# A graph layer on one NeuronCore: the one-hot's row of numbers read from PSUM in place of SBUF

## The chip, the core and the metric

The kernel runs on one core of one Trainium2 chip. The time is device microseconds of that core, from the start to the end of one execution. The changed kernel is measured beside the kernel before on the same chip.

## What is computed

One message-passing layer over a graph of 12,500 nodes and 212,500 directed edges, sorted by destination, with 128 features, in float32:

```
msg      = relu(concat(x[src], edge_attr) @ W_msg + b_msg)      # one row per edge
mean_msg = segment_sum(msg, dst) / max(count(dst), 1)           # one row per node
h        = concat(x, mean_msg) @ W_upd + b_upd
h        = layernorm(h) * gamma + beta
out      = layernorm(x + relu(h + x))
```

## The kernel before

**Tiles and blocks.** The edges are cut into 104 blocks (`NB`) of 2048 edges. A block is four groups (`s` = 0 to 3) of four tiles of 128 edges. The product of `x` with the upper half of `W_msg`, bias included, is made once for all nodes in a first stage of some 65 us and written to DRAM as `y_rows`. From then on a message is `relu(y_rows[src] + edge_attr @ W_msg_lower)`.

**GpSimd (POOL)** fetches the rows `y_rows[src]` with indirect DMAs (line 564), one per tile of 128 edges, into `rows`, a ring of eight groups. It issues 1467 of them, one after the other. From block 6 on a block has 14 of them; the other two tiles of its last group come as columns that VectorE and ScalarE copy inside SBUF (`copy_columns`, lines 1053 and 462). Before the gathers of a group POOL waits until VectorE has added the group that held the same ring slot two blocks earlier (line 574).

**VectorE (DVE)** works in the order of `run_block`: the one-hot of the block (`make_onehot`, line 923), then for each group the add of the edge product in PSUM and the gathered rows in SBUF (line 1093), with column copies between. In block b it also does three steps of the update of earlier node tiles: `third` after s = 1, `second` after s = 2, and `roll` (line 1057), the zeroing of segments (line 930) and `fourth` (line 1021) after s = 3. The one-hot of the next block follows `fourth` directly.

**The one-hot** compares, for the block's 16 tiles, 48 numbers 0 to 47 (`WINDOW`) with the relative destination of each edge: one `tensor_tensor` of 128 x 768 with `is_equal`. Both inputs lie in SBUF: `iota_f[:, 0:48]`, repeated for each tile, and `dst_rel`, repeated along the 48 numbers. The output `onehot` is in SBUF too, with two halves for even and odd blocks.

**TensorE (PE)** makes the edge products of a group (line 663; line 665 with columns) into PSUM banks 0 to 2 and, two groups behind, adds up the messages of a group with the one-hot (lines 688 and 692) in banks 4 to 7. In block b, after the sums at s = 1, comes `update_tile(b-3)` (lines 701 to 703), which writes `own`, `summed` and `counted` into columns 0 to 256 of bank 3 (`PRODUCTS`). Before the sums at s = 2 it waits for the one-hot of block b (line 770). Bank 3 is read by VectorE alone, in `second`, and once early on by line 1123.

**ScalarE (ACT)** does the relu (line 491), its share of the column copies, the square roots and the copies of finished segments. **SyncE (SP)** loads edges and node tiles and stores results.

Of the kernel before, what the change touches and what calls it, by code (L numbers as in the profile page):

```python
# [29 lines left out]
P = 128  # L30
TILES = 16
# [4 lines left out]
LAG = 2  # L36
# [9 lines left out]
BANK = 512  # L46
COLUMN_TILES = (2, 2)
MOST_TILES = max(COLUMN_TILES)
# [11 lines left out]
PRODUCTS = 3  # L60
# [5 lines left out]
F32 = mybir.dt.float32  # L66
# [7 lines left out]
def sizes(n_nodes, n_edges):  # L74


    blocks = -(-n_edges // (2 * BLOCK)) * 2
    node_tile = min(P, n_nodes // blocks)
    tiles = -(-n_nodes // node_tile)
    per_pass = WIDE * YRING  # L80
    columns = -(-(n_nodes + P) // per_pass) * per_pass
    window = -(-(3 * GROUP * P * n_nodes) // (2 * n_edges) // 16) * 16
    return blocks, node_tile, tiles, columns, max(16, min(window, P))


def graph_layer(nc, xT, x_rows, edgesT, src_tiles, dst_tiles, dst_rows, w_msg, b_msg, w_upd, b_upd, gamma, beta,
                out, n_nodes, n_edges):
    NB, NT, NTILES, COLS, WINDOW = sizes(n_nodes, n_edges)
    F = w_msg.shape[1]
# [4 lines left out]
    NS = NB * GROUPS  # L94
    SEG = NT + WINDOW
    assert all(ACT_FIRST[half] + sum(map(sum, ACT_CHUNKS[half])) == COLUMNS for half in range(2))
    assert 2 * SEG <= BANK and 2 * F + 1 <= 2 * SEG
    assert NB % 2 == 0 and LISTED % 2 == 0 and LISTED >= 6 and ZRING <= PRODUCTS
    NWIDE = COLS // WIDE
    YGROUPS = COLS // WIDE  # L100
# [6 lines left out]
    with ExitStack() as ctx:  # L107
        def sb(name, shape, dt=F32):
            return ctx.enter_context(nc.sbuf_tensor(name, shape, dt))

        def sem(name):
            return ctx.enter_context(nc.semaphore(name))
# [12 lines left out]
        iota_i = sb("iota_i", [P, WIDE], I32)  # L125
        iota_f = sb("iota_f", [P, WIDE])
# [36 lines left out]
        wide_dst = sb("wide_dst", [P, TILES])  # L163
        dst_row = sb("dst_row", [P, BLOCK], I32)

        x_all = acc[:, 0, :]
        x_bytes = acc[:, :, :].rearrange("p a n -> p (a n)").bitcast(U8)
        spare = [0]
# [13 lines left out]
        seg_last = carve(REST * 2 * SEG).rearrange("p (t a n) -> p t a n", t=REST, a=2)  # L182
        y_out = acc[:, 1, COLS - STAGED:COLS].rearrange("p (k n) -> p k n", k=YRING)
        dst_f = msg[:, :, :].rearrange("p a b -> p (a b)")[0:NB, 0:BLOCK].rearrange("p (g e) -> p g e", g=GROUPS)
        wide_onehot = dst_row[:, :].bitcast(F32).rearrange("p (k n) -> p k n", k=GROUP)
        last = dst_row[:, :].bitcast(F32)
        RF = REST * F
# [11 lines left out]
        early_turned += early_rows[-1:]  # L199


        banks = ctx.enter_context(nc.psum_tensor("banks", [P, 8, 512], F32))
        zp = banks[:, 0:4, :]
        sums = banks[:, 4:6, :]
        hp = banks[:, 6:8, :]
# [23 lines left out]
        last_copied = sem("last_copied")  # L229
        roll_done = sem("roll_done")  # L230
        places_in = sem("places_in")
        column_f_made = sem("column_f_made")
        columns_turned = sem("columns_turned")
        columns_made = sem("columns_made")
# [12 lines left out]
        onehot_ready = sem("onehot_ready")  # L247
# [11 lines left out]
        h_ready = sem("h_ready")  # L259
# [50 lines left out]
        def has_columns(b):  # L310
            return LISTED <= b <= LAST_COLUMNS

        def column_blocks(b):
            return (b - LISTED) // 2 + 1
# [314 lines left out]
        def _(pe):  # L629
# [24 lines left out]
            def edge_products(s, bank, edges, early=None, turned=None, column_tiles=0):  # L654


                for j in range(GROUP):
                    tile = GROUP * s + j
                    x_cols = early_turned[early][:, j * P:(j + 1) * P] if early is not None else None
                    if turned is not None and tile >= TILES - column_tiles:  # L660
                        x_cols = turned[:, (tile - FIRST_COLUMN_TILE) * P:(tile - FIRST_COLUMN_TILE + 1) * P]
                    z = zp[:, bank, j * F:(j + 1) * F]
                    last = pe.matmul(z, edges[:, tile * P:(tile + 1) * P], wm[:, 1, :], start=True, stop=x_cols is None)  # L663
                    if x_cols is not None:
                        last = pe.matmul(z, x_cols, wm[:, 0, :], start=False, stop=True)  # L665
                return last
# [12 lines left out]
            def load_places(first, groups):  # L679

                return register_values(mybir.EngineType.PE, places[0:1, bass.ds(SUM_LAG + first, groups)],
                                       0, (SEGMENTS - 1) * BANK + NT - 1)

            def sum_group(group, s, half, place):

                pe.wait_ge(relu_done, group + 1)
                for j in range(GROUP):
                    pe.matmul(seg_places[:, bass.ds(place, WINDOW)], msg[:, s, j * F:(j + 1) * F],  # L688
                              onehot[:, half, GROUP * s + j, :], start=False, stop=(j == GROUP - 1), skip_group_check=True)
                for j in range(GROUP):  # L690

                    last = pe.matmul(seg_places[0:COUNTED, bass.ds(place + SEG, WINDOW)], ones[:, 0:COUNTED],  # L692
                                     onehot[:, half, GROUP * s + j, :].bitcast(BF16)[:, 1::2],
                                     start=False, stop=(j == GROUP - 1), skip_group_check=True)
                last.then_inc(sums_ready, 1)
# [10 lines left out]
            def update_tile(t):  # L706
                pe.wait_ge(node_in[t % 2], 32 * (t // 2 + 1))
                if t == 0:
                    pe.wait_ge(consts_in, 16 * 4)
                else:  # L710

                    pe.wait_ge(second_step, SECOND * t)
                update(t, products_of(PRODUCTS), lambda _: xT_buf[:, t % 2, :],
                       lambda _: seg_sums[:, t % 2, 0, 0:NT], lambda _: seg_sums[:, t % 2, 1, 0:NT])
# [34 lines left out]
            def run_block(b):  # L749
                half = b % 2  # L750
                early = b < EARLY_BLOCKS
                block_places = load_places(GROUPS * b - SUM_LAG, GROUPS)
                for s in range(GROUPS):
                    group = GROUPS * b + s
                    if s == 0:
                        pe.wait_ge(edges_in[half], 16 * (b // 2 + 1))

                    pe.wait_ge(added[(group - ZRING) % RING], (group - ZRING) // RING + 1)
                    if early:
                        pe.wait_ge(turned_back, group + 1)  # L760
                    turned = None
                    if has_columns(b) and s == GROUPS - 1:

                        pe.wait_ge(dve_columns[half], DVE_PARTS[half] * column_blocks(b))
                        pe.wait_ge(act_columns[half], ACT_PARTS[half] * column_blocks(b))
                        turned = turned_x[:, half, :]
                    edge_products(s, group % ZRING, edge_buf[:, half, :], early=group if early else None,
                                  turned=turned, column_tiles=COLUMN_TILES[half]).then_inc(z_ready, 1)
                    if s == SUM_LAG:
                        pe.wait_ge(onehot_ready, b + 1)  # L770

                        pe.wait_ge(seg_zeroed, max(SEGMENTS, b + SEGMENTS - 2))
                    sum_group(group - SUM_LAG, (s - SUM_LAG) % GROUPS, half if s >= SUM_LAG else 1 - half, block_places[s])
                    if s == 1 and b >= LAG + 1:
                        update_tile(b - LAG - 1)

            for b in range(1, FIRST):
                run_block(b)
# [8 lines left out]
            for b in range(FIRST, NB):  # L787
                run_block(b)
# [35 lines left out]
        def _(dve):  # L824
            step = [0]

            def prepared(ins):

                step[0] += 1
                ins.then_inc(prep, 1)  # L830
                dve.wait_ge(prep, step[0])
# [9 lines left out]

            dve.wait_ge(const_made, CONSTS)
            prepared(dve.tensor_copy(iota_f[:, :], iota_i[:, :]))
            prepared(dve.tensor_copy(done_f[:, :], done_nodes[:, :]))
            dve.tensor_scalar(ident[:, :], ident_i, 0.0, None, ALU.is_equal).then_inc(ident_made, 1)
            dve.wait_ge(bias_in, 16)
# [70 lines left out]
            assert step[0] == PREP  # L917

            def make_onehot(b):
                if b > 1:  # L920

                    dve.wait_ge(sums_ready, GROUPS * (b - 1))
                dve.tensor_tensor(onehot[:, b % 2, :, :],  # L923
                                  iota_f[:, 0:WINDOW].unsqueeze(1).to_broadcast([P, TILES, WINDOW]),
                                  dst_rel[:, b, :, :].rearrange("p g j -> p (g j)").unsqueeze(2)
                                  .to_broadcast([P, TILES, WINDOW]), ALU.is_equal).then_inc(onehot_ready, 1)

# [180 lines left out]
            def gathers_into(slot, b):  # L1108
                return sum(tiles_gathered(c, slot % GROUPS) for c in range(EARLY_BLOCKS, b + 1) if c % 2 == b % 2)

            make_onehot(0)
            zero_segments(0, 2)

# [149 lines left out]
```

## Time and profile before

| | before |
|---|---|
| median of 3 runs | 1891.35 us (1887.11 to 1893.12) |
| profiled execution: time | 1892.62 us |
| profiled execution: span of the core | 1890.8 us |
| mean granted TensorE clock | 0.689 of full speed |
| busy: PE / DVE / ACT / POOL | 84% / 85% / 89% / 75% |
| gathers on POOL (line 564) | 1467 in all |

Busy time is time in which an engine executes an instruction that the profile counts; for POOL the time between two gathers is not in it. In the chain of work that ended last, "issue" is time in which the engine waited for nothing that the profile shows. In a timeline a row is one instruction, or several like it in a row (x8); in brackets stands how long the engine had been idle before it, and what ended that.

### The profile page before, as it was taken

To read this page: it belongs to the slowest core of one execution; us is meant where nothing else is said; L and a number is where in the kernel's file an instruction comes from. 1 tells how busy PE (TensorE), PEld (TensorE's weight loads), DVE (VectorE), ACT (ScalarE), POOL (GpSimd) and SP (SyncE) were. 2 spreads that over 40 slices of the span, in tenths; PEclk is the share of its full clock that TensorE was granted. 3 is DMA by queue.
4 is the path that set the end of the run, shared out by engine and by line. 5 is a ranking of instruction groups with operands and counts; after the bars stand their busy time and mean duration, and the time that the engine had idled before them with its cause. 6 is when DMAs were issued, how large, how long until landed. Compare 5 with 4: busy or idle time off the path is not lost.

```text
span 1890.8 us, 53685 instructions
## 1 busy us (share of the span) xinstructions
PE 1588.4 (84%) x9686; PEld 1487.2 (79%) x9686; DVE 1611.1 (85%) x13211; ACT 1676.7 (89%) x14707; POOL 1411.4 (75%) x1478
## 2 busy tenths in 40 slices
PE   5988888888888888988888988888888888888985
PEld 5988787887877787878877877787787877777874
DVE  4379988889888888898888888888888888898885
ACT  0259999999999999999999999999999999999981
POOL 7777777777777777777777777777777777777773
PEclk8986757667677767576667576667667677767576
DMA  9744334344334434334334344344334344334331
GB/s 293 247 155 131 113 126 132 111 129 131 112 127 130 126 114 130 116 123 131 110 127 132 111 129 130 109 129 131 111 129 131 111 128 131 119 120 131 112 128 43
DMA packets 124542, 244.82 MB, mean 129 GB/s; under 512 B 44504, under 2 KB 83730, under 8 KB 110786
## 3 DMA queue, kind: packets, MB, share of 16 engines
q1 hardware_dynamic: 75337, 141.69, 22.5%
q0 software_dynamic: 46944, 96.24, 17.5%
q10 hardware_dynamic: 1921, 3.43, 0.6%
q14 instruction: 258, 2.11, 0.4%
q8 instruction: 82, 1.34, 0.3%
HBM read 228.12 MB, written 13.12 MB: 128 GB/s over the span
## 4 chain that ended last, share of the span: by engine, by line
POOL 72%; issue 23%; PE 2%; DVE 1%; DMA 1%; ACT 0%; POOLq 0%; SPq 0%; DVEq 0%
POOL rows L564 72%; PE banks L639 1%; DMA acc<-xT 1%; DVE acc L838 0%; PE banks L650 0%; PE banks L688 0%; PE banks L665 0%; PE banks L663 0%; DMA rows<-y_rows,src_idx 0%; DMA y_rows<-acc 0%; PE banks L701 0%; DVE most L854 0%; DVE least L852 0%; ACT rows L447 0%; PE banks L702 0%
## 5 line engine op out<-in xcount | busy, mean ns | idle before, releaser
L564 POOL DMA_INDIRECT rows<-y_rows,src_idx x1371 | 1316.9, 961 | 417.7 <-issue 417.7
L462 ACT ACTIVATE acc<-acc 128x4 uint8 x13968 | 1408.1, 190 | 51.0 <-issue 41.4
L1053 DVE COPY acc<-acc 128x4 uint8 x10864 | 889.3, 195 | 53.7 <-issue 51.4
L688 PE MATMUL banks<-acc,msg 128*128 128x48 f32 x3328 | 630.7, 351 | 263.6 <-ACT msg L491 262.3
L688 PEld LDWEIGHTS banks<-acc,msg 128*128 128x128 f32 x3328 | 608.9, 274 | 307.3 <-issue 306.5
L663 PE MATMUL banks<-wm,edge_buf 128*128 128x128 f32 x3328 | 700.8, 366 | 1.0 <-DVE acc L1123 1.0
L663 PEld LDWEIGHTS banks<-wm,edge_buf 128*128 128x128 f32 x3328 | 595.9, 263 | 17.5 <-issue 1.2
L491 ACT ACTIVATE msg<-msg 128x512 f32<-128x512 f32 x416 | 255.9, 615 | 71.6 <-DVE msg L1093 38.1
L1093 DVE TENSOR_TENSOR msg<-banks,rows 128x512 f32<-128x512 f32 x404 | 274.6, 680 | 27.1 <-DMA rows<-y_rows,src_idx 19.9
L692 PE MATMUL banks<-acc,ones 128*32 128x48 bf16 x1664 | 129.9, 204 | 0.0
L665 PE MATMUL banks<-wm,acc 128*128 128x128 f32 x388 | 105.9, 369 | 0.0
L692 PEld LDWEIGHTS banks<-acc,ones 128*32 128x32 bf16 x1664 | 77.6, 104 | 30.5
L923 DVE TENSOR_TENSOR acc<-iota_f,dst_rel 128x768 f32<-128x768 f32 x104 | 98.9, 951 | 0.1
L665 PEld LDWEIGHTS banks<-wm,acc 128*128 128x128 f32 x388 | 90.1, 285 | 0.0
L701 PE MATMUL banks<-wu,xT_buf 128*120 128x128 f32 x204 | 78.6, 488 | 0.0
L452 ACT ACTIVATE stdev<-moments,eps 120x1 f32<-120x1 f32 (+1 forms) x206 | 58.5, 284 | 15.5 <-DVE moments L961 15.5
L471 ACT ACTIVATE acc<-banks 128x336 f32<-128x336 f32 x102 | 46.0, 451 | 24.3 <-issue 24.1
L976 DVE TENSOR_TENSOR xbeta<-x_buf,beta_b 120x128 f32<-120x128 f32 x102 | 30.1, 295 | 42.7 <-issue 42.3
L956 DVE BATCH_NORM_STATS2 stats<-hid 120x6 f32<-120x128 f32 x204 | 60.1, 294 | 7.0
L702 PE MATMUL banks<-wu,acc 128*120 128x128 f32 x210 | 65.6, 415 | 0.0
L967 DVE RECIPROCAL rstd<-stdev 120x1 f32<-120x1 f32 (+1 forms) x206 | 31.6, 154 | 38.0 <-issue 37.2
L564 POOL DMA_INDIRECT rows<-y_rows,first_idx x48 | 47.2, 983 | 18.0 <-issue 18.0
(90 smaller groups left out, 753.8 us busy)
## 6 DMA issues: line engine op xcount, KB each, us to landing
edge_buf<-edgesT SPq DMA_DIRECT2D x104, 1024.0 KB
rows<-y_rows,src_idx POOLq DMA_INDIRECT x1371
acc<-xT SPq DMA_DIRECT2D x25, 256.0 KB, 5.5
y_rows<-acc SPq DMA_DIRECT2D x25, 256.0 KB, 4.8
xT_buf<-xT SPq DMA_DIRECT2D x102, 60.0 KB
x_buf<-x_rows SPq DMA_DIRECT2D x102, 60.0 KB
out<-out_buf SPq DMA_DIRECT2D x102, 60.0 KB
acc<-columns_of_blocks SPq DMA_DIRECT2D x97, 1.0 KB
```

The lines of the kernel that those rows point to most:

```text
L462: ins = act.activation(x_bytes[:, 4 * to:4 * to + 4], x_bytes[:, bass.ds(value - COLUMN_BASE, 4)], ACT.Copy)
L491: act.activation(msg[:, s, :], msg[:, s, :], ACT.Relu).then_inc(relu_done, 1)
L564: pool.indirect_dma_start(into[:, j * F:(j + 1) * F], None, table, bass.IndirectOffsetOnAxis(ap=indices[:, tile:tile + 1].bitcast(U32), ax ...
L663: last = pe.matmul(z, edges[:, tile * P:(tile + 1) * P], wm[:, 1, :], start=True, stop=x_cols is None)
L665: last = pe.matmul(z, x_cols, wm[:, 0, :], start=False, stop=True)
L688: pe.matmul(seg_places[:, bass.ds(place, WINDOW)], msg[:, s, j * F:(j + 1) * F], onehot[:, half, GROUP * s + j, :], start=False, stop=(j = ...
L692: last = pe.matmul(seg_places[0:COUNTED, bass.ds(place + SEG, WINDOW)], ones[:, 0:COUNTED], onehot[:, half, GROUP * s + j, :].bitcast(BF16 ...
L701: pe.matmul(own, x_t(t), wu[:, 0, :], start=True, stop=True, skip_group_check=True)
L702: pe.matmul(summed, total(t), wu[:, 1, :], start=True, stop=True, skip_group_check=True)
L923: dve.tensor_tensor(onehot[:, b % 2, :, :], iota_f[:, 0:WINDOW].unsqueeze(1).to_broadcast([P, TILES, WINDOW]), dst_rel[:, b, :, :].rearran ...
L1053: ins = dve.tensor_copy(x_bytes[:, 4 * to:4 * to + 4], x_bytes[:, bass.ds(value - COLUMN_BASE, 4)])
L1093: dve.tensor_tensor(msg[:, s, :], zp[:, group % ZRING, :], rows[:, slot, :], ALU.add)\
```

## The change

The numbers 0 to 47 get a second home: columns 464 to 511 of PSUM bank 3, the bank of the update's products. VectorE writes them there once at the start, from `iota_i`, and the one-hot reads them from there; its second input and its output stay in SBUF. Since TensorE writes into bank 3 too (`update_tile`), the two are kept apart in time. TensorE now waits for the one-hot of block b at s = 1, before the sums of that step and `update_tile(b-3)`; before, that wait stood at s = 2. VectorE waits, before the one-hot of block b, for the update issued in block b-1 (`h_ready` at b-3), and before the first for the numbers.

```diff
-    assert 2 * SEG <= BANK and 2 * F + 1 <= 2 * SEG
+    assert 2 * SEG <= BANK and 2 * F + 1 <= BANK - WINDOW and MOST_TILES * P <= BANK - WINDOW
...
+        numbers = banks[:, PRODUCTS, BANK - WINDOW:BANK]
...
+        numbers_made = sem("numbers_made")
...
+                    if s == 1:
+
+                        pe.wait_ge(onehot_ready, b + 1)
                     if s == SUM_LAG:
-                        pe.wait_ge(onehot_ready, b + 1)
 
                         pe.wait_ge(seg_zeroed, max(SEGMENTS, b + SEGMENTS - 2))
...
             prepared(dve.tensor_copy(iota_f[:, :], iota_i[:, :]))
+            dve.tensor_copy(numbers, iota_i[:, 0:WINDOW]).then_inc(numbers_made, 1)
...
             def make_onehot(b):
+                if b == 0:
+                    dve.wait_ge(numbers_made, 1)
+                if b >= LAG + 2:
+
+                    dve.wait_ge(h_ready, b - LAG - 1)
                 if b > 1:
 
                     dve.wait_ge(sums_ready, GROUPS * (b - 1))
                 dve.tensor_tensor(onehot[:, b % 2, :, :],
-                                  iota_f[:, 0:WINDOW].unsqueeze(1).to_broadcast([P, TILES, WINDOW]),
+                                  numbers.unsqueeze(1).to_broadcast([P, TILES, WINDOW]),
```

## Rows read from the trace of the kernel before

**Rows 1.** The page, the chain of work that ended last, by engine.
```profile
POOL 72%; issue 23%; PE 2%; DVE 1%; DMA 1%; ACT 0%; POOLq 0%; SPq 0%; DVEq 0%
```
**Rows 2.** Waits, whole run: engine, line, waited for: us in total, times, longest.
```profile
POOL rows L564 <- issue: 445.2, 1450, 3.7
...
PE banks L688 <- ACT msg L491: 262.3, 197, 3.6
```
**Rows 3.** Timeline at the end: start us, us, instruction [idle before].
```profile
1862.40 0.94 POOL L564 DMA_INDIRECT rows<-y_rows,src_idx  x1 [0.30 <-issue]
1864.44 0.69 DVE L1093 TENSOR_TENSOR msg<-banks,rows 128x512 f32<-128x512 f32 x1 [3.48 <-DMA rows<-y_rows,src_idx]
```
**Rows 4.** Groups by line on POOL, whole run: count, busy us, mean ns.
```profile
L564 POOL DMA_INDIRECT rows<-y_rows,src_idx x1371 | 1316.9, 961 | 417.7 <-issue 417.7
L564 POOL DMA_INDIRECT rows<-y_rows,first_idx x48 | 47.2, 983 | 18.0 <-issue 18.0
```
**Rows 5.** Timeline: a one-hot and the gather that starts 0.12 us behind it.
```profile
1128.91 0.95 DVE L923 TENSOR_TENSOR acc<-iota_f,dst_rel 128x768 f32<-128x768 f32 x1
1129.03 1.64 POOL L564 DMA_INDIRECT rows<-y_rows,src_idx  x1 [0.30 <-issue]
```
**Rows 6.** Timeline: a one-hot and an add, each with the gather that overlaps it.
```profile
1006.65 0.95 DVE L923 TENSOR_TENSOR acc<-iota_f,dst_rel 128x768 f32<-128x768 f32 x1
...
1007.43 0.99 POOL L564 DMA_INDIRECT rows<-y_rows,src_idx  x1 [0.30 <-issue]
...
1008.69 0.69 DVE L1093 TENSOR_TENSOR msg<-banks,rows 128x512 f32<-128x512 f32 x1
...
1008.72 0.94 POOL L564 DMA_INDIRECT rows<-y_rows,src_idx  x1 [0.30 <-issue]
```
**Rows 7.** Timeline: a short operation with both inputs in SBUF, and a gather.
```profile
852.63 0.29 DVE L1006 SCALAR_TENSOR_TENSOR hid<-hid,x_buf 120x128 f32<-120x128 f32 x1
852.69 1.05 POOL L564 DMA_INDIRECT rows<-y_rows,src_idx  x1 [0.30 <-issue]
```
**Rows 8.** Groups by line on VectorE, shapes apart: count, busy us, mean ns.
```profile
L1093 DVE TENSOR_TENSOR msg<-banks,rows 128x512 f32<-128x512 f32 x404 | 274.6, 680 | 27.1 <-DMA rows<-y_rows,src_idx 19.9 <-PE banks L663 3.9 <-DMA rows<-y_rows,first_idx 2.2
L923 DVE TENSOR_TENSOR acc<-iota_f,dst_rel 128x768 f32<-128x768 f32 x104 | 98.9, 951 | 0.1
...
L1002 DVE SCALAR_TENSOR_TENSOR hid<-hid,rstd,xbeta 120x128 f32<-120x128 f32 x102 | 36.0, 353 | 3.6
L987 DVE SCALAR_TENSOR_TENSOR hid<-banks,inv,hid 120x128 f32<-120x128 f32 x102 | 35.8, 351 | 3.6
...
L976 DVE TENSOR_TENSOR xbeta<-x_buf,beta_b 120x128 f32<-120x128 f32 x102 | 30.1, 295 | 42.7 <-issue 42.3
L982 DVE TENSOR_TENSOR hid<-banks,bias_upd 120x128 f32<-120x128 f32 x102 | 28.5, 279 | 0.0
```
**Rows 9.** Line 923 from 840 to 960, 985 to 1130 and 1125 to 1152 us.
```profile
L923 DVE TENSOR_TENSOR acc<-iota_f,dst_rel x7: 950/951/952, 844.4 to 952.4; 128x768 f32<-128x768 f32 x7
...
L923 DVE TENSOR_TENSOR acc<-iota_f,dst_rel x9: 946/950/951, 989.1 to 1128.9; 128x768 f32<-128x768 f32 x9
...
L923 DVE TENSOR_TENSOR acc<-iota_f,dst_rel x2: 951/951/951, 1128.9 to 1148.2; 128x768 f32<-128x768 f32 x2
```
**Rows 10.** The gathers from 844 to 952 and from 989 to 1128 us.
```profile
L564 POOL DMA_INDIRECT rows<-y_rows,src_idx x85 | 83.5, 982 | 25.9 <-issue 25.9
...
L564 POOL DMA_INDIRECT rows<-y_rows,src_idx x112 | 106.3, 949 | 34.1 <-issue 34.1
```
**Rows 11.** Timeline of TensorE, and one add, in the block after the one-hot at 1006.65.
```profile
1006.83 1.94 PE L688 MATMUL banks<-acc,msg 128*128 128x48 f32 x8 [0.61 <-ACT msg L491]
...
1010.25 2.06 PE L663 MATMUL banks<-wm,edge_buf 128*128 128x128 f32 x8
...
1016.47 0.68 DVE L1093 TENSOR_TENSOR msg<-banks,rows 128x512 f32<-128x512 f32 x1
...
1019.65 1.09 PE L688 MATMUL banks<-acc,msg 128*128 128x48 f32 x8 [0.53 <-ACT msg L491]
```

More of the change, by code:

```diff
@@ L164, in graph_layer @@
         dst_row = sb("dst_row", [P, BLOCK], I32)
+        banks = ctx.enter_context(nc.psum_tensor("banks", [P, 8, 512], F32))
         x_all = acc[:, 0, :]
@@ L199, in graph_layer @@
         early_turned += early_rows[-1:]
-        banks = ctx.enter_context(nc.psum_tensor("banks", [P, 8, 512], F32))
         zp = banks[:, 0:4, :]
```

## The prediction

> **What bounds the kernel now.** I read the chain of work that ended last first: GpSimd's gathers and the time in which GpSimd waits for nothing visible make up 95% of it [rows 1]. The second look is at the waits: before a gather POOL sits idle 445.2 us in 1450 pieces, the longest 3.7 us [rows 2]. Without that one, 441.5 / 1449 = 0.305 us each, a fixed gap between two gathers; POOL never waits for a free slot in the ring in the steady part. So the gathers run as one unbroken stream, 0.945 + 0.305 = 1.25 us each when nothing is in their way, and 1467 x 1.25 = 1834 us of a span of 1890.8. The third look is at the end: the last gather starts at 1862.40, and the add that uses it has been idle 3.48 us for its landing [rows 3]. The stream of POOL sets the end, and every microsecond taken out of it is a candidate for the end of the kernel.
>
> **What lies in that stream beside its 1.25 us.** The mean gather takes 961 ns and the 48 listed ones 983 [rows 4], against a typical one of 0.94 to 0.95 us [rows 6]. That is 1316.9 - 1371 x 0.945 = 21.3 us, and 47.2 - 48 x 0.945 = 1.8 us; the other 48 gathers have 0.6 us. Together 23.8 us. The timeline shows where it comes from. A gather that starts 0.12 us after a one-hot takes 1.64 us and ends at 1130.67, which is 0.81 us after the one-hot's end at 1129.86 [rows 5]. One that starts 0.78 us after a one-hot, with 0.17 us of it left, takes 0.99 us and ends at 1008.42, again 0.82 us behind the one-hot's end at 1007.60 [rows 6]. So a gather that is about to do something 0.13 us after its start is held until the one-hot is over and then needs the remaining 0.82 us. Those that start from 0.1 us before a one-hot to 0.82 us after it all show this pattern, 91 of them in the trace. An add of 0.68 us, one input in PSUM and one in SBUF, doesn't hold the gather that starts 0.03 us after it: 0.94 us [rows 6]; 201 gathers start in the same place of an add, and none takes over 0.95 us. A short operation with both inputs in SBUF does hold, for as long as it lasts: 1.05 us behind line 1006 [rows 7]. What decides is thus two inputs in SBUF, not the length of the operation. The change leaves the one-hot one input in SBUF.
>
> The Trainium skill, SBUF - State Buffer, section Who interferes with whom, has this rule: a VectorE instruction with two SBUF inputs contends with a GpSimd instruction that reads SBUF. The same section infers that a tensor_tensor does not stall descriptor generation, because that needs the write side. By this inference the one-hot would hold no gather and the change would save nothing; the rows on 1.64 and 0.99 us speak against it.
>
> **The change part by part.**
>
> *Holds removed.* Of the 23.8 us, the short operations with two SBUF inputs (lines 976, 997, 1002, 1006, 1057) keep theirs. The one of 1.05 us cost 0.105 us [rows 7]; fourteen gathers over 1.0 us lie behind such operations, so about 1.5 us, and the early subtraction of line 907 has 0.7. What is left for the one-hots is 21.6 us. I take 21.5, with bounds of 20 and 22.
>
> *The one-hot's own time on VectorE.* No one-hot with a PSUM input is in the trace. Nearest pairs, the same work with one input moved: 279 ns (PSUM, line 982) against 295 (SBUF, line 976), and 351 (PSUM, line 987) against 353 (line 1002) [rows 8]. The line through 279 ns at 128 and 680 ns at 512 elements gives 947 ns at 768, against 951 now. The upper bound is the add's rate taken whole, 680 / 512 x 768 = 1020 ns, that is 69 ns more. I take no change, since the pairs differ in that input alone.
>
> The Trainium skill, VectorE: DVE Perf Modes, section on the TRN2 errata, gives 58 cycles of fixed cost for SBUF inputs and 120 for PSUM, at 0.96 GHz. By that each one-hot would take 65 ns more, an estimate from the page; the pairs of rows don't show it.
>
> *VectorE's new waits.* The wait for `h_ready` at b-3 is already met: `second` of the block before waited for the same update. It costs a pass through the sequencer, 0 to 0.05 us a block, since a wait and a register load stand between the one-hot and the next copies. The copy of the numbers at the start is one instruction under 0.43 us in a stage where POOL fetches on its own: nothing.
>
> *TensorE's wait moved forward.* In block b the sums at s = 1 belong to s = 3 of the block before. They started at 1006.83 while the one-hot ran from 1006.65 to 1007.60 [rows 6, 11]. They would now start some 0.8 us later, and behind them in PE's queue are `update_tile` and the edge products of s = 2. Those began at 1010.25 and took 2.06 us, so they were ready at 1012.31; the add that uses them began at 1016.47 [rows 11]. With 0.8 us less, over 3 us of cover remain. The delay is soaked up in PE's next idle time, 0.53 us before 1019.65 and 0.61 us before 1006.83 [rows 11], of a total of 262.3 us, 2.5 us a block [rows 2]. Cost nothing; without the cover 0.8 to 0.95 us a block.
>
> *What is late next.* VectorE. Its own pace has to be read from a place where POOL isn't in its way. From 989 to 1129 us the one-hots happen to fall between the gathers, which take 949 ns on the mean there; from 844 to 952 they take 982 [rows 10]. The block pitch is (1128.9 - 989.1) / 8 = 17.48 us in the first stretch and (952.4 - 844.4) / 6 = 18.0 in the second [rows 9]. So VectorE kept up with a nearly unheld POOL for eight blocks running. POOL alone needs 14 x 1.25 = 17.50 us a block. After the change POOL is still the bound, but by 0.02 us in a block where now it is by 0.2 (21.5 us over 104). VectorE can then hardly catch up when a landing came late. After the one-hot at 1128.9 the next starts at 1148.2, 19.3 us later [rows 9], of which 0.7 is the held gather of 1.64 us and about 1 a landing that came late. Now such a lag is closed within a few blocks. I charge 1 to 3 us for a lag that isn't closed at the end and take 2.
>
> **The sum.** 1892.6 (profiled time) - 21.5 + 2 = 1873.1 us. The median of the runs is 1.3 us below the profiled one, so 1871.8; I forecast 1872 us. A measurement of this kernel can tell about 0.3% from no change, 5.7 us, so the bound for faster is 1885.7.
>
> **The rivals.**
>
> *VectorE takes over.* If the one-hot costs 69 ns more and the new wait 50, VectorE's pitch is 17.48 + 0.12 = 17.60 instead of 17.50. Over the some 98 blocks that is 10 us given back: 1882. For it: the margin of 0.02 us. Against it: the pairs of rows 8. Chance 0.18. A smaller give-back of 0.05 us a block ends at 1877, which I count to the forecast.
>
> *The holds stay.* If the hold came from the one-hot's output, or from `dst_rel` read through a broadcast, and not from the pair of SBUF inputs, nothing would change but the waits: 1891 us. Against it: the add also writes SBUF and has an SBUF input, and holds nothing. Chance 0.07.
>
> *Slower, by TensorE's wait.* The place is PE's queue at s = 1. If the edge products of s = 2 reach the add later than it could start, VectorE waits up to 0.9 us a block, and the next one-hot, for which PE waits, is later too, so that the loss feeds itself. It decides when the cover of over 3 us is used up, at which PE would have to run some 3 us a block later than in rows 11. Beyond that point a loss of 0.4 us a block on the 17.50 gives 98 x 0.4 = 39 us: 1911. For it: PE is busy 84% at a granted clock of 0.689. Against it: the idle time of 2.5 us a block. Chance 0.06. A one-hot more than 0.25 us longer on PSUM would also end above the time before; with the upper bound of 69 ns I give it 0.02.
>
> **How the numbers follow.** The forecast, from 1867 to 1878, has 0.67; VectorE as the bound, 1878 to 1886, 0.18; holds that stay 0.07; slower 0.08. The range reaches from 1866 (all of 22 us and a further 2 from the lag and the runs' own spread) to 1886, and holds about 0.85. Faster by over 0.3%: 0.67 and nearly all of the 0.18, 0.84. Within 0.3%: the holds that stay and the rest, 0.08. Slower 0.08.
>
> **What the profile afterwards would show.** Holds: the mean gather at 946 to 948 ns instead of 961, and no gather of over 1.1 us behind a one-hot. One-hot: 940 to 960 ns; at 1010 or more the first rival is on. Pitch: one-hots 17.5 us apart over the whole run. End: the last gather near 1841 us, and the add behind it still waiting for a landing; if it waits for nothing there, VectorE sets the end. PE: more idle time before line 688, ended by the one-hot, and no wait of VectorE's adds on the edge products; if there is one, the slower rival is on. If the gathers are free and the time is still above 1886, my reading of VectorE's pace was wrong.

## The result and the profile after

The changed kernel takes 1875.57 us, median of 11 runs (1873.18 to 1888.11), against 1892.92 (1887.11 to 1896.45, 11 runs) for the kernel before: a ratio of 0.9923, 95% interval 0.9905 to 0.9941, or 17.35 us less. Eight of the 11 runs lie between 1873 and 1877, three at 1885, 1887 and 1888. The profiled execution took 1873.18 us, with a span of 1871.3 and a granted clock of 0.687.

The page of the changed kernel: the chain of work that ended last by engine, then groups by line (count, busy us, mean ns, idle before).

```profile
ACT 78%; PE 7%; DVE 5%; issue 4%; ACTq 4%; DMA 1%; DVEq 0%; SPq 0%
...
L566 POOL DMA_INDIRECT rows<-y_rows,src_idx x1371 | 1299.5, 948 | 417.8 <-issue 417.8
...
L933 DVE TENSOR_TENSOR acc<-banks,dst_rel 128x768 f32<-128x768 f32 x104 | 98.8, 950 | 0.1
...
L566 POOL DMA_INDIRECT rows<-y_rows,first_idx x48 | 46.2, 962 | 17.5 <-issue 17.2
```

The gathers answer to rows 4. What they take beyond 0.945 us each is now 1299.5 - 1295.6 = 3.9 us and 46.2 - 45.4 = 0.8, together 4.7 where it was 23.1: 18.4 us less. The one-hot takes 950 ns against 951 [rows 8], with 104 executions. And the chain that ended last is no longer POOL's [rows 1] but ScalarE's. The timeline shows a gather that starts 0.12 us behind a one-hot, as in rows 5, one that starts just before a one-hot, and what an operation with two inputs in SBUF still does:

```profile
751.18 0.95 DVE L933 TENSOR_TENSOR acc<-banks,dst_rel 128x768 f32<-128x768 f32 x1
...
751.30 0.94 POOL L566 DMA_INDIRECT rows<-y_rows,src_idx  x1 [0.30 <-issue]
...
1333.88 0.35 DVE L1031 TENSOR_SCALAR out_buf<-hid,moments,rstd 120x128 f32<-120x128 f32 x1
1334.06 0.97 POOL L566 DMA_INDIRECT rows<-y_rows,src_idx  x1 [0.30 <-issue]
1334.14 0.95 DVE L933 TENSOR_TENSOR acc<-banks,dst_rel 128x768 f32<-128x768 f32 x1
...
1341.40 0.33 DVE L1007 SCALAR_TENSOR_TENSOR hid<-hid,moments,gamma_b 120x128 f32<-120x128 f32 x1
1341.57 0.98 POOL L566 DMA_INDIRECT rows<-y_rows,src_idx  x1 [0.30 <-issue]
```

The gather at 751.30 takes 0.94 us where the one of rows 5, in the same place, took 1.64. It is so everywhere: of the gathers that start from 0.05 to 0.80 us behind a one-hot, 79 before the change took 0.96 to 1.72 us, 20.7 us more than at 0.945 each; 59 after it took 0.94 or 0.95. The gather at 1334.06 starts 0.08 us before its one-hot. In the kernel before, the gathers in that place took 0.98 or 0.99 us, so they weren't held by the one-hot. What ends some 0.8 us before the gather's end, at 1334.23 against 1335.03, is the operation of line 1031, which is 1021 in the kernel before. It has one tensor input in SBUF, not two.

Line 933 over three stretches: count, shortest, median and longest ns, first and last start.

```profile
L933 DVE TENSOR_TENSOR acc<-banks,dst_rel x7: 949/950/951, 839.3 to 945.4; 128x768 f32<-128x768 f32 x7
...
L933 DVE TENSOR_TENSOR acc<-banks,dst_rel x8: 949/950/952, 998.5 to 1122.0; 128x768 f32<-128x768 f32 x8
...
L933 DVE TENSOR_TENSOR acc<-banks,dst_rel x91: 944/950/952, 205.3 to 1793.3; 128x768 f32<-128x768 f32 x91
```

These answer to rows 9. The pitch is 106.1 / 6 = 17.68 us, 123.5 / 7 = 17.64, and over the whole middle of the run 1588.0 / 90 = 17.64. It is the same wherever one looks, while before it was 18.0 in one stretch and 17.48 in another. But it isn't the 17.50 of GpSimd's stream. From 205 to 1793 us the kernel runs at a pace that neither the gathers nor the forecast explains.

The end, from the timeline:

```profile
1843.76 0.94 POOL L566 DMA_INDIRECT rows<-y_rows,src_idx  x1 [0.30 <-issue]
1845.65 0.69 DVE L1103 TENSOR_TENSOR msg<-banks,rows 128x512 f32<-128x512 f32 x1 [0.54 <-DMA rows<-y_rows,src_idx]
```

Against rows 3 the last gather starts 18.6 us earlier and the add below it 18.8. The add is that of the last group but one, in both kernels: it waits for the gather before the last one. The last gather, a single tile, is used by an add that follows 2.3 us later. The add still waits for a landing, but for 0.54 us instead of 3.48. The gathers themselves wait for nothing but the fixed gap, in the changed kernel too (417.8 us of "issue" above), so their stream still sets where the last one starts, whatever engine the chain names. So the kernel lags behind its gathers in the middle and has caught up just at the end: the last two blocks of VectorE and ScalarE have no column copies to make.

### The profile page after: what moved, and what is told of

Its sections match the earlier page's. It is cut to its first block, busy times and chain, and to the rows that moved or that the text cites. A ratio compares the mean times of both kernels' runs of the same rounds, so it can differ in the third digit from the quotient of the medians.

```text
span 1871.3 us, 53888 instructions
## 1 busy us (share of the span) xinstructions
PE 1586.8 (85%) x9686; PEld 1491.0 (80%) x9686; DVE 1620.7 (87%) x13212; ACT 1674.7 (89%) x14707; POOL 1393.2 (74%) x1478
## 4 chain that ended last, share of the span: by engine, by line
ACT 78%; PE 7%; DVE 5%; issue 4%; ACTq 4%; DMA 1%; DVEq 0%; SPq 0%
ACT acc L464 64%; ACT msg L493 10%; ACTq L331 4%; ACT acc L473 2%; DVE acc L1063 2%; PE banks L665 2%; PE banks L690 2%; ACT stdev L454 2%; PE banks L641 1%; DMA acc<-xT 1%; PE banks L667 1%; DVE msg L1103 1%; DVEq L331 0%; PE banks L694 0%; PE banks L652 0%
## 5 line engine op out<-in xcount | busy, mean ns | idle before, releaser
L566 POOL DMA_INDIRECT rows<-y_rows,src_idx x1371 | 1299.5, 948 | 417.8 <-issue 417.8
L1063 DVE COPY acc<-acc 128x4 uint8 x10864 | 878.0, 198 | 42.5 <-issue 36.7
L933 DVE TENSOR_TENSOR acc<-banks,dst_rel 128x768 f32<-128x768 f32 x104 | 98.8, 950 | 0.1
L566 POOL DMA_INDIRECT rows<-y_rows,first_idx x48 | 46.2, 962 | 17.5 <-issue 17.2
```

Source lines behind the costliest of these rows:

```text
L566: pool.indirect_dma_start(into[:, j * F:(j + 1) * F], None, table, bass.IndirectOffsetOnAxis(ap=indices[:, tile:tile + 1].bitcast(U32), ax ...
L933: dve.tensor_tensor(onehot[:, b % 2, :, :], numbers.unsqueeze(1).to_broadcast([P, TILES, WINDOW]), dst_rel[:, b, :, :].rearrange("p g j -> ...
L1063: ins = dve.tensor_copy(x_bytes[:, 4 * to:4 * to + 4], x_bytes[:, bass.ds(value - COLUMN_BASE, 4)])
```

## The experiments

The theory was that ScalarE now sets the pace, with 17.64 us a block for its column copies and relus, that it did so whatever memory the one-hot reads, and that GpSimd's holds had hidden it before. The rivals: VectorE at its own pace, as in the prediction, and the new waits, TensorE's above all. The pitch of the one-hots tells them apart. It is the time between the first and the last one-hot from 200 to 1800 us by their number less one; for the kernel before it is (1783.7 - 207.5) / 89 = 17.71.

**GpSimd out of the way, one-hot on SBUF.** In the kernel before:

```diff
         def tiles_gathered(b, s):
 
             tiles = tiles_with_edges(GROUPS * b + s)
+            if b >= LISTED and s == 0:
+                tiles = min(tiles, GROUP - 1)
```

> The kernel before, with one gather fewer in every block from block 6 on (13 instead of 14; the fourth tile of a block's first group uses the rows that the ring slot held before, so its messages are not the reference's). GpSimd then needs 13 x 1.25 = 16.25 us a block and is out of the way: what is left is the pace of the other engines with the one-hot reading SBUF. ScalarE theory (ScalarE's own stream of column copies takes about 17.64 us a block, whichever memory the one-hot reads): one-hots 17.64 us apart, span about 1870, as in the changed kernel. VectorE theory of the prediction (17.48 us a block): span about 1855. Theory that the new waits of the change made the others slower: 17.48 us here too, and more only in the changed kernel.

Measured: 1885.87 us, a single run, with a span of 1884.1.

**The same in the changed kernel.**

> The changed kernel with the same gather left out in every block from block 6 on (same part of the output is off). ScalarE theory: 17.64 us a block, the same as with the one-hot on SBUF and the same as the changed kernel with all gathers. Theory of the new waits: 0.1 to 0.2 us a block more than the kernel before with 13 gathers.

Measured: 1870.78 us, a single run, with a span of 1868.9. The one-hots and the gathers of both, first with the one-hot on SBUF:

```profile
L925 DVE TENSOR_TENSOR acc<-iota_f,dst_rel x91: 945/952/955, 206.7 to 1793.6; 128x768 f32<-128x768 f32 x91
...
L566 POOL DMA_INDIRECT rows<-y_rows,src_idx x1273 | 1240.9, 975 | 459.3 <-issue 365.0 <-DVE msg L1095 94.3
```

and with it on PSUM:

```profile
L935 DVE TENSOR_TENSOR acc<-banks,dst_rel x91: 949/951/952, 204.1 to 1790.9; 128x768 f32<-128x768 f32 x91
...
L568 POOL DMA_INDIRECT rows<-y_rows,src_idx x1273 | 1204.3, 946 | 496.2 <-issue 364.0 <-DVE msg L1105 132.3
```

The pitch is 1586.9 / 90 = 17.63 in the first and 1586.8 / 90 = 17.63 in the second. So the pace of the other engines is 17.63 in both, neither the PSUM input nor the new waits cost anything in it, and the 17.48 that I had read from rows 9 is not a pace that the kernel can keep. The theory that the waits set the pace falls; a smaller cost of theirs to VectorE, hidden behind the slowest engine, is not excluded by it. The pair also gives the hold by itself: 1240.9 - 1273 x 0.945 = 37.9 us with the one-hot on SBUF and 1.3 us with it on PSUM. In the first the span missed what was expected of a ScalarE-bound kernel, about 1870, by 14 us. Its last gather starts at 1827.94 against 1825.32 in the second, which is 2.6 us of it. The busy time of the engines from 1828 to 1848 us shows where more of it lies; the columns are busy us and instructions of PE, PEld, DVE, ACT and POOL, the granted clock, the DMAs' share, GB/s. First e1, one-hot on SBUF:

```profile
1828.00:1848.00 20.00, 19.43 (x98) 18.50 (x99) 9.78 (x28) 7.70 (x46) 0.89 (x1) 0.50 0.08 17
```

then with the one-hot on PSUM:

```profile
1828.00:1848.00 20.00, 20.00 (x167) 19.16 (x168) 13.59 (x45) 7.63 (x28) 0.00 (x0) 0.87 0.11 31
```

In this stretch TensorE is busy nearly throughout in both. At a granted clock of 0.50, the lower level of 1.2 GHz, it got through 98 matmuls; at a mean of 0.87, so mostly at the higher level of 2.4 GHz, through 167. With the lag to make up there, the last block runs at TensorE's speed. That the clock accounts for most of the 15 us between the two is argued from this one pair of profiles, which differ in the one-hot's input too.

**Waits kept, one-hot back on SBUF.** In the changed kernel:

```diff
-                                  numbers.unsqueeze(1).to_broadcast([P, TILES, WINDOW]),
+                                  iota_f[:, 0:WINDOW].unsqueeze(1).to_broadcast([P, TILES, WINDOW]),
```

> The changed kernel with all its waits and the copy into PSUM kept, but the one-hot reads the numbers from SBUF again. If the two SBUF inputs are what holds the gathers, the holds come back in full: sum of gather time over 0.945 us about 24 us, time as before, 1892 (ratio 0.998 to 1.002 to the kernel before). If the order of the waits had brought the gain, it stays near 1875.

Measured: 1890.94 us, 10 runs from 1882.65 to 1898.05, ratio 0.9971 (0.9950 to 0.9992). The ratio lies just below the expected 0.998 to 1.002. Most of the gain is gone with the operand, so the operand brought it. The holds are back only in part in the profiled run, which was the fastest of the ten, and the chain is POOL's again:

```profile
POOL 72%; issue 23%; PE 2%; DVE 1%; DMA 1%; POOLq 0%; ACT 0%; SPq 0%; DVEq 0%
...
L566 POOL DMA_INDIRECT rows<-y_rows,src_idx x1371 | 1308.4, 954 | 417.8 <-issue 417.8
```

1308.4 - 1295.6 = 12.8 us, against 21.3 in rows 4 and 3.9 with the one-hot on PSUM. More gathers than before were held by a one-hot, 89 against 79, but they fell later in it, and together it cost 11.9 us against 20.7. How much a run pays thus depends on where in a one-hot each gather happens to fall. That may be why the times spread over 15 us, but no slower run has a profile that would show it. The 0.3% that is left of the gain isn't separated from that.

**ScalarE relieved, in the changed kernel.** The copies left out are the last two of each portion:

```diff
-            def copy_columns(slot, at, values):
-                for e, value in enumerate(values):
+            def copy_columns(slot, at, values, left_out=0):
+                for e, value in enumerate(values[:len(values) - left_out]):
...
-                            copy_columns(slot, at, values)
+                            copy_columns(slot, at, values, left_out=2 if b + 1 >= LISTED + 2 else 0)
```

> The changed kernel with two column copies fewer in each of ScalarE's eight portions of a block, from block 8 on (16 of 144 copies a block; the columns left out keep older values, so messages of 16 edges a block are not the reference's). It takes about 16 x 0.095 = 1.5 us a block off ScalarE alone. ScalarE theory: the pitch of the one-hots falls from 17.64 to GpSimd's 17.55, the lag behind the gathers stays small, and the runs at 1885 and above are gone; the time falls only to 1868 to 1873, since GpSimd's stream is the next bound and the last blocks made up the lag anyway. If VectorE sets the pace: pitch stays at 17.64, time at 1875.

Measured: 1874.29 us, 4 runs from 1872.94 to 1875.97, ratio 0.9882 (0.9835 to 0.9929). The pitch:

```profile
L933 DVE TENSOR_TENSOR acc<-banks,dst_rel x91: 945/951/953, 204.4 to 1783.1; 128x768 f32<-128x768 f32 x91
```

1578.7 / 90 = 17.54, down from 17.64: ScalarE was what set it. The time hardly moves, for the reason foreseen, that GpSimd's stream ends where it ended: the last gather starts at 1843.18, in the changed kernel at 1843.76. It came out 1 us above the expected range.

**Both relieved.** The edits of the second and the fourth experiment together.

> Both relieved: the changed kernel with 13 gathers a block from block 6 on and 16 of ScalarE's 144 column copies left out from block 8 on (messages of the edges concerned are not the reference's). What is left is the own pace of VectorE and TensorE. ScalarE theory: the pitch of the one-hots falls below GpSimd's 17.5 us, to 17.3 to 17.45, since VectorE alone was never the slowest. VectorE theory: it stays at 17.5 or above.

Measured: 1856.67 us, a single run.

```profile
L935 DVE TENSOR_TENSOR acc<-banks,dst_rel x92: 948/950/953, 202.4 to 1794.9; 128x768 f32<-128x768 f32 x92
```

1592.5 / 91 = 17.50 us. That is the pace with GpSimd and ScalarE both out of the way, above the expected 17.3 to 17.45 and at the value that I had given to the VectorE theory. Between 500 and 1700 us TensorE waits for the one-hot, and no wait of VectorE names TensorE. These are TensorE's longest wait and VectorE's:

```profile
PE banks L692 <- DVE acc L935: 194.1, 59, 4.4
...
DVE acc L1065 <- issue: 29.9, 75, 0.8
```

So the 17.50 is VectorE's own. The three streams of this kernel thus need 17.50 (GpSimd, unheld), 17.50 (VectorE) and 17.63 to 17.64 us (ScalarE) a block, and ScalarE is the slowest by little.

**TensorE's wait later.**

```diff
-                    if s == 1:
-
-                        pe.wait_ge(onehot_ready, b + 1)
                     if s == SUM_LAG:
...
                     sum_group(group - SUM_LAG, (s - SUM_LAG) % GROUPS, half if s >= SUM_LAG else 1 - half, block_places[s])
+                    if s == 1:
+                        pe.wait_ge(onehot_ready, b + 1)
```

> The changed kernel with TensorE's wait for the one-hot put behind the sums of s = 1, directly before the update that writes the one-hot's bank. ScalarE theory: pitch stays at 17.64, time at that of the changed kernel within 0.3%; TensorE's waits on the one-hot before line 690 (26 us in all) go. Theory that this wait set the pace: pitch falls to 17.5.

Measured: 1873.34 us, 4 runs, ratio 0.9868 (0.9850 to 0.9885); the changed kernel on the same chip 1874.45 and 0.9881 (below). The same within the uncertainty. The pitch is (1794.4 - 208.1) / 90 = 17.63. TensorE's waits on the one-hot are gone from its list, 36.5 us in 16 pieces in the changed kernel beside it:

```profile
PE banks L690 <- DVE acc L933: 36.5, 16, 3.0
```

That was idle time off the critical path.

**Two copies a block moved from ScalarE to VectorE.**

```diff
-DVE_CHUNKS = (((16, 12),) * 4,) * 2
-ACT_CHUNKS = (((20, 16),) * 4,) * 2
+DVE_CHUNKS = (((16, 12),) * 3 + ((17, 13),),) * 2
+ACT_CHUNKS = (((20, 16),) * 3 + ((19, 15),),) * 2
```

> The changed kernel with two column copies of a block moved from ScalarE (142 instead of 144) to VectorE (114 instead of 112); the output is complete. ScalarE's pace falls by 2 x 0.095 = 0.19 to 17.45, VectorE's rises by 2 x 0.08 = 0.16 to at most 17.5. ScalarE theory: the pitch falls to GpSimd's 17.52 to 17.56, the lag at block 102 nearly goes, and with it the runs at 1885 and above; median 1871 to 1874. If VectorE had no room for two copies: pitch 17.6 or more, time as the changed kernel's.

Measured: 3800.46 us, twice the time. Line 331, which loads a portion's column numbers into registers, from 1800 to 1840 us:

```profile
L331 DVEq TENSOR_LOAD <-acc x9: 845/1097/2980, 1800.9 to 1838.3; - x9
L331 ACTq TENSOR_LOAD <-acc x9: 3219/3452/4332, 1800.9 to 1838.6; - x9
```

In the changed kernel, from 1000 to 1400 us, the same loads on ScalarE took:

```profile
L331 ACTq TENSOR_LOAD <-acc x182: 1011/1169/1290, 1000.5 to 1399.8; - x182
```

ScalarE's portions now began at number 114 or further by multiples of 4, instead of 112 (the last of a block at 241), and every load took about three times as long, mostly with 20 or 16 numbers as before. VectorE's, whose portions still began at a multiple of 4 except the last, did so in one load of the block. The experiment says nothing about the copies.

**The same, with starts at multiples of four.**

```diff
-DVE_CHUNKS = (((16, 12),) * 4,) * 2
-ACT_CHUNKS = (((20, 16),) * 4,) * 2
+DVE_CHUNKS = (((16, 12),) * 4, ((16, 12),) * 3 + ((16, 16),))
+ACT_CHUNKS = (((20, 16),) * 4, ((20, 16),) * 3 + ((20, 12),))
```

> The changed kernel with four column copies moved from ScalarE to VectorE in every second block (ScalarE 144 and 140, VectorE 112 and 116; output complete), so that every list of columns starts at a multiple of four numbers again, which it did not in the run with two copies moved. If it was that start that made the register loads take 3.2 to 4.3 us there, they are back at 0.85 to 1.25 us and the time is near 1874. ScalarE's pace is 17.64 - 0.19 = 17.45 on the mean, VectorE's 17.50 + 0.16 = 17.66 at most. Expected pitch 17.60 to 17.66, time 1873 to 1876, no gain: both engines have less than 0.15 us a block to give.

Measured: 1875.00 us, 5 runs from 1874.24 to 1883.42, ratio 0.9914 (0.9876 to 0.9953). The loads:

```profile
L331 ACTq TENSOR_LOAD <-acc x182: 774/1159/1292, 1000.2 to 1399.3; - x182
```

They are back at 1.16 us. The pitch is (1796.6 - 206.5) / 90 = 17.67, just above the expected range: the last place has passed from ScalarE to VectorE. Moving these four copies gains nothing.

**ScalarE relieved, in the kernel before.** The edit of the fourth experiment.

> The kernel before, one-hot on SBUF, with 16 of ScalarE's 144 column copies left out from block 8 on (messages of the edges concerned are not the reference's). ScalarE is out of the way, as it was in the changed kernel with the same copies left out (pitch 17.54, 1874). Theory that GpSimd with its holds bounds the kernel before: pitch 17.68 to 17.75 and the time of the kernel before within 0.3%, so the change alone is worth 0.15 to 0.2 us a block. If ScalarE was a bound before, too: pitch near 17.6 and 5 to 10 us less.

Measured: 1893.87 us, 10 runs, ratio 1.0001 (0.9979 to 1.0023).

```profile
L923 DVE TENSOR_TENSOR acc<-iota_f,dst_rel x90: 945/952/973, 204.8 to 1784.3; 128x768 f32<-128x768 f32 x90
```

1579.5 / 89 = 17.75 us. ScalarE bounded nothing before; GpSimd with its holds did. Set against the 17.54 with the change and ScalarE relieved, the change is worth 0.21 us a block where no other engine takes over, by one profile of each. In time it is a ratio of 1.0001 against 0.9882.

**The changed kernel once more.**

> The changed kernel itself, beside the others on this chip. ScalarE theory: pitch 17.64 in the profile; most runs at 1873 to 1877, some at 1884 to 1888, according to whether TensorE's granted clock is at its higher level in the last two blocks, where the lag of some 10 us behind the gathers has to be made up. If the clock in the last blocks has nothing to do with it, profiles of longer and shorter runs show the same level there.

Measured: 1874.45 us, 5 runs from 1872.98 to 1877.81, ratio 0.9881 (0.9865 to 0.9897), the kernel before having run at 1897.39 beside it. Pitch (1792.6 - 206.2) / 90 = 17.63. None of these runs was at 1884 or above, so no profile of such a run exists, and the expectation on them stays untested. That those runs are the ones with the low clock in the last blocks fits the pair of profiles above, but is not shown.

## Why the prediction was right, and where it wasn't

*Right: GpSimd bound the kernel, and the one-hot's two SBUF inputs held the gathers.* With the operand moved, the gathers behind a one-hot take 0.94 or 0.95 us. With the operand put back most of the gain went (ratio 0.9971), and with 13 gathers the excess was 37.9 us against 1.3. By the Trainium skill, SBUF - State Buffer, section Who interferes with whom, an instruction with two SBUF inputs contends with a GpSimd instruction that reads SBUF: the traces agree. The same section's inference that a tensor_tensor leaves descriptor generation alone does not hold for these gathers.

Four readings in that part were off, without bearing on the forecast. 79 gathers were held by a one-hot, not 91. Those that start 0.08 or 0.09 us before it owe their 0.98 or 0.99 us to the operation ahead of it, line 1021, and two that started 0.02 us before it took 0.94. "What decides is thus two inputs in SBUF" is too narrow: line 1021 has one, and the gathers that start 0.17 to 0.19 us behind it end some 0.82 us behind its end. And the add at 1864.44 [rows 3] doesn't use the last gather but the one before it.

*Mis-sized: 21.5 us of holds removed.* The one-hots' share was sized well: 20.7 us, and it is gone. But the gathers' excess fell by 18.4 only. The other operations, to which I had left what they cost before, cost more now. Behind the operation of line 997, now 1007, six gathers were held for 0.3 us together before, and 33 for 2.6 us in the changed kernel: with the pitch even, the gathers meet it in the same few places again and again, as at 1341.57.

*Right: the PSUM input costs VectorE nothing* (950 ns against 951), and the pair of rows 8 decided it. The 65 ns more, an estimate from the Trainium skill, VectorE: DVE Perf Modes, section on the TRN2 errata, are not in the trace.

*Right as far as it was tested: the waits cost nothing.* The pitch with 13 gathers is 17.63 with and without them, and TensorE's wait placed later changes nothing that can be measured. What they cost VectorE alone was not measured without ScalarE in front of it.

*Wrong: "What is late next. VectorE."* It is ScalarE. The prediction went through VectorE and TensorE and never asked for ScalarE's own pace, though it was the engine with the largest busy share. I had taken the stretch from 989 to 1129 us as proof that all but GpSimd could go at 17.48 us. In that stretch ScalarE was falling behind. Here are the relu of the add at 1008.69 [rows 6], and the add and the relu of the same group seven blocks later, from the timeline of the kernel before:

```profile
1010.41 0.61 ACT L491 ACTIVATE msg<-msg 128x512 f32<-128x512 f32 x1
...
1130.94 0.69 DVE L1093 TENSOR_TENSOR msg<-banks,rows 128x512 f32<-128x512 f32 x1
...
1133.93 0.61 ACT L491 ACTIVATE msg<-msg 128x512 f32<-128x512 f32 x1
```

The relu starts 1.03 us behind the end of its add in the first (1009.38) and 2.30 in the second (1131.63). 1.27 us in seven blocks is 0.18 a block, and 17.48 + 0.18 = 17.66, close to the 17.64 that the changed kernel then had. In the kernel before, this distance never gets further: taken at the first add of each block, it rises and falls between 0.03 and 2.3 us from 170 us to the end. In the changed kernel it grows to 2.4 us by 540 us and stays there, between 2.0 and 2.7 in every block up to 1811 us. One such place is the add at 1336.31, which ends at 1336.99, with its relu at 1339.40:

```profile
1336.31 0.68 DVE L1103 TENSOR_TENSOR msg<-banks,rows 128x512 f32<-128x512 f32 x1
...
1339.40 0.61 ACT L493 ACTIVATE msg<-msg 128x512 f32<-128x512 f32 x1
```

From there VectorE goes at ScalarE's pace. Between 500 and 1700 us these are all of ScalarE's waits, none for another engine, and the one wait of VectorE that names ScalarE, before the roll, for the copy of a finished segment. In the kernel before it doesn't occur:

```profile
ACT acc L464 <- issue: 25.8, 136, 0.5
ACT acc L473 <- issue: 17.0, 68, 0.5
...
DVE acc L1067 <- ACT acc L473: 6.6, 26, 0.5
```

*Wrong in size and in its place: "2 us for a lag that isn't closed at the end".* By the pitch the lag behind the gathers in the middle is several times that, some (17.64 - 17.50) x 90 = 13 us less GpSimd's remaining holds. Beside the run with ScalarE relieved, whose last gather starts 0.6 us earlier, the one-hot of the last block but one starts at 1828.56 against 1818.22, so the kernel is some 10 us behind that run there. It is made up almost wholly in the last block, where the add below the last gather starts at 1845.65 against 1845.51. VectorE's rival shows the same gap: by its arithmetic a pitch of 17.64 would have given back 0.14 x 98 = 14 us, and it didn't, because that loss doesn't reach the end.

*That the number came so close is partly luck.* In the profiled runs the time fell by 19.4 us, where 19.5 were forecast. The last gather came 18.6 us earlier instead of 21.5, the add behind it lost nothing where 2 were charged, and the stretch from that add to the end was 0.7 us shorter, for which nothing was charged. The misses cancel. The median of 11 runs is 3.6 us above the forecast and 2.4 above its own profiled run, three of the 11 runs being at 1884.6 or above, and why those are longer is open.

*The rivals.* Holds that stay and a loss by TensorE's wait did not come about. That another engine takes over did happen in the middle of the run, but with another engine than the one named, and without its price.

## What to carry to other kernels

Where GpSimd issues indirect DMAs back to back and bounds the kernel, look at each VectorE operation with both inputs in SBUF: here every gather that started 0.05 to 0.80 us behind such a one of 0.95 us waited for its end, and moving one input to PSUM freed it at no cost that could be measured. To find out which engine is next, one undisturbed stretch is not enough: check in it that the distance between the engines doesn't grow, here from the add to its relu, since a few blocks of buffering make the engines ahead of the slowest look faster than the kernel can be. And if the stages' ends differ, as here in blocks with and without column copies, a lag of the middle can be won back, or not, in the last microseconds.

## What the runs showed of the hardware that was not expected

A register load on ScalarE of 16 or 20 numbers took 1.17 us on the median where the list starts at a multiple of four numbers of 4 bytes, and 3.2 to 4.3 us from 1800 to 1840 us of the run where nearly all lists started two further; the time of the kernel doubled.

A gather was held by a one-hot with two SBUF inputs where the one-hot had started at least 0.05 us before it and still ran when the gather was 0.13 us old. From the end of the one-hot it took 0.82 us more. Where the gather came first, by 0.02 us, it took its usual 0.94 us and the one-hot 0.97 instead of 0.95. VectorE can lose more than that: line 1021, 0.34 us at its shortest, took 0.55 where it started 0.44 us into a gather.

With 13 gathers the excess of GpSimd's gathers was 37.9 us instead of 21.3. GpSimd then waits for VectorE once a block, so the two go in one rhythm, and most of the gathers beside a one-hot started 0.3 to 0.5 us behind it.
